# Weights transposed on the host and cast by DMAs, and the first feed-forward product in halves of 256 tokens

**Trace summary.** One profiled execution on the slowest core, in us unless ns is written; L12 is line 12 of the kernel. 1 busy time (PEld: TensorE's weight loads), 2 busy tenths in 40 slices (PEclk: granted clock), 3 DMA queues, 4 the chain that ended last, 5 costly groups with the idle time before them and its releaser, 6 DMA issues.

```text
span 5490.1 us, 40811 instructions; the slowest of 8 cores (5450.0 to 5490.1 us)
## 1 busy us (share of the span) xinstructions
PE 2743.0 (50%) x12765; PEld 1204.6 (22%) x12960; DVE 2544.7 (46%) x2198; ACT 1770.0 (32%) x2562; POOL 498.6 (9%) x570
## 2 busy tenths in 40 slices
PE   3452333323333233342222323898896444488988
PEld 3221111111111111110100112333332222233333
DVE  0108999179994499973999500001101333211010
ACT  2314555135552255531555223211111222212111
POOL 1140111201112011110000010100000000100000
PEclk9786666666666666676665755898897666698989
DMA  8432000510003300015000284422224211323222
GB/s 129 101 47 36 19 20 20 74 64 20 20 19 43 95 20 19 20 20 103 12 12 12 77 153 121 148 85 65 77 81 87 65 60 58 125 79 92 89 66 66
DMA packets 185914, 345.37 MB, mean 63 GB/s; under 512 B 49924, under 2 KB 70532, under 8 KB 184676
## 3 DMA queue, kind: packets, MB, share of 16 engines
q1 hardware_dynamic: 137126, 247.51, 14.6%
q0 software_dynamic: 39360, 86.84, 10.6%
q10 hardware_dynamic: 9216, 8.39, 0.5%
HBM read 301.06 MB, written 71.45 MB: 68 GB/s over the span
## 4 chain that ended last, share of the span: by engine, by line
PE 33%; DVE 28%; DMA 12%; issue 11%; DVEq 7%; ACT 5%; POOL 2%; another core or an unknown queue 1%; ACTq 1%; SPq 0%; POOLq 0%
DVE m_hall L455 16%; PE f_pA L979 9%; PE f_pA L951 8%; DVE m_dBall L448 5%; DVEq L411 4%; DMA m_yfr<-s_yfc 4%; PE f_pA L986 2%; PE a_pA L765 2%; PE m_pB L832 2%; DVEq L459 2%; PE f_pA L956 1%; DMA p_wnat<-W 1%; PE f_pR L765 1%; POOL m_diag L1094 1%
## 5 line engine op out<-in xcount | busy, mean ns | idle before, releaser
L455 DVE TENSOR_TENSOR_SCAN m_hall<-m_dA,carry,m_dBall 128x512 bf16<-128x512 f32 x1024 | 1342.8, 1385 | 11.8 <-issue 11.0
L882 PE MATMUL m_pB<-m_gall,eye 128*128 128x512 bf16 x1018 | 366.1, 537 | 1439.3 <-DVE m_gall L463 1438.8
L665 ACT ACTIVATE m_dA<-m_delta,A_fm 128x512 f32<-128x512 f32 x1024 | 731.9, 721 | 946.5 <-DVE m_hall L455 853.9
L951 PE MATMUL f_pA<-f_xn,f_w 128*128 128x512 bf16 x1992 | 504.8, 394 | 38.5 <-DMA f_w<-s_W1T 35.5
L378 DVE BATCH_NORM_STATS2 stat<-xres 128x6 f32<-128x512 f32 x64 | 44.4, 694 | 1018.7 <-DMA xres<-s_x 825.5
L979 PE MATMUL f_pA<-f_w,f_h 128*128 128x512 bf16 x2000 | 499.5, 413 | 14.7 <-DMA f_vfl<-f_vsb 9.0
L882 PEld LDWEIGHTS m_pB<-m_gall,eye 128*128 128x128 bf16 x1024 | 127.3, 129 | 1666.3 <-issue 1638.2
L505 DVE TENSOR_TENSOR xres<-xres,b_bc 128x1024 f32<-128x1024 f32 x32 | 39.2, 1225 | 754.5 <-PE f_pA L986 754.5
L1094 POOL TENSOR_TENSOR m_diag<-convw_fm,eye 128x1920 bf16<-128x1920 f32 x64 | 237.0, 3703 | 1419.9 <-PE m_pB L832 1361.1
L711 ACT ACTIVATE f_h<-f_pA,b_fm 128x512 bf16<-128x512 f32 x256 | 175.9, 687 | 381.9 <-PE f_pA L956 381.8
L448 DVE TENSOR_TENSOR m_dBall<-m_dxb,m_bcB 128x8192 bf16<-128x8192 bf16 x64 | 283.2, 4425 | 5.9
(11 more groups left out here) (150 smaller groups left out, 3301.3 us busy)
## 6 DMA issues: line engine op xcount, KB each, us to landing
f_w<-s_W1T SPq DMA_DIRECT2D x256, 256.0 KB, 2.7
xres<-s_x SPq DMA_DIRECT2D x96, 512.0 KB, 3.4
s_x<-xres SPq DMA_DIRECT2D x48, 512.0 KB, 2.6
xres<-x SPq DMA_DIRECT2D x32, 512.0 KB, 4.2
m_wz<-s_WinT POOLq DMA_DIRECT2D x64, 256.0 KB, 3.0
m_wzz<-s_WinT SPq DMA_DIRECT2D x64, 256.0 KB, 2.8
m_wouta<-s_WoutT SPq DMA_DIRECT2D x64, 256.0 KB, 2.9
f_w<-s_W2T POOLq DMA_DIRECT2D x64, 256.0 KB, 13.0
```

Source lines behind the costliest of these rows:

```text
L455: e.tensor_tensor_scan(out=hall[:, n, :], data0=dAb[:, n % 2, :], data1=dBx[:, n, :], initial=carry[:, c * 16 + n:c * 16 + n + 1], op0=ALU ...
L665: e.activation(out=dAb[:, n % 2, :], in_=delta[:, sl, :], func=AF.Exp, scale=A_fm[:, c, n:n + 1]).then_inc(m_dA, 1)
L882: m = e.matmul(out=m_pB[:, sl, 0:TQ], lhsT=eye[:, :], rhs=gall[:, n, :], start=(n == 0), stop=(n == 15))
L951: e.matmul(out=f_pA[:, sl, 0:TQ], lhsT=w1s[:, g % 3, k * 128:(k + 1) * 128], rhs=xh[:, k, 0:TQ], start=(k == 0), stop=False)
```

**Timings so far.**

- median of 3 runs (lowest to highest): 5502.2 us (5499.85 to 5540.22)
- the profiled execution, its time: 5491.67 us
- its span on the slowest core (all cores): 5490.1 us (5450.0 to 5490.1)
- busy PE / PEld / DVE / ACT / POOL: 2743.0 / 1204.6 / 2544.7 / 1770.0 / 498.6 us

**Reference program.**

```python
x = x + mamba_block(layernorm(x), ...)   # ED = 2048, N = 16 states, K = 15 taps
x = x + ffn(layernorm(x), ...)
x = x + block_attention(layernorm(x), ...)   # 16 heads, blocks of 64 tokens
x = x + ffn(layernorm(x), ...)

# mamba_block(x): xn = normalised x * gamma + beta
xz = xn @ W_in.T + b_in; xin, z = split(xz)             # 2048 channels each
xc = silu(causal_depthwise_conv15(xin) + conv_b)
dt_low, B, C = split(xc @ W_x.T)                        # 64, 16, 16
delta = softplus(dt_low @ W_dt.T + b_dt)
h = h * exp(delta * A) + delta * B * xc; y = sum_n(h * C)   # scan over tokens
return x + (((y + xc * D) * silu(z)) @ W_out.T + b_out)

# ffn(x): m1, m2 are rank-one products of 16 tokens of x
h = gelu(x @ W1.T + scale * x @ m1.T + b1)              # 4096 wide
return h @ W2.T + scale * h @ m2.T + b2
```

**Patch.** The host hands over all weights of the scan and feed-forward layers already transposed, in f32. Both weight stages and their transposes are gone. In the first quarter the projection's tiles are loaded straight from these inputs with a cast, on GpSimd's queue; beside that, DRAM-to-DRAM DMAs of the same queue write bf16 copies for the later quarters and layers. `beta` is now added when the normalised tokens are evicted, rather than folded into the bias by matmuls. Two of the five barriers go. The first feed-forward product is done in two halves of 256 tokens, each with its own pass over the weight tile, its own PSUM bank and its own GELU. The core of the diff:

```diff
 # scalar_prog, ln_tiles, kind "mamba"
-                                     func=AF.Copy, scale=gam_fm[:, k:k + 1])
+                                     func=AF.Identity,
+                                     scale=gam_fm[:, k:k + 1], bias=bet_fm[:, k:k + 1])
...
 # scalar_prog, ffn
-                    e.wait_ge(g_f1, g + 1)
-                    e.activation(out=hT[:, c, :], in_=f_pA[:, c % 2, 0:TQ], func=AF.Gelu,
-                                 bias=b1_fm[:, c:c + 1]).then_inc(g_h, 1)
+                    for hf in range(2):
+                        e.wait_ge(g_f1, 2 * g + hf + 1)
+                        e.activation(out=hT[:, c, hf * 256:(hf + 1) * 256],
+                                     in_=f_pA[:, c % 2, hf * 512:hf * 512 + 256], func=AF.Gelu,
+                                     bias=b1_fm[:, c:c + 1]).then_inc(g_h, 1)
...
 # tensor_prog, ffn
-                    if g >= 2:
-                        e.wait_ge(g_h, g - 1)
-                    for k in range(8):
-                        e.matmul(out=f_pA[:, sl, 0:TQ], lhsT=w1s[:, g % 3, k * 128:(k + 1) * 128],
-                                 rhs=xh[:, k, 0:TQ], start=(k == 0), stop=False)
+                    for hf in range(2):
+                        if g >= 2:
+                            e.wait_ge(g_h, 2 * (g - 2) + hf + 1)
+                        acc = f_pA[:, sl, hf * 512:hf * 512 + 256]
+                        for k in range(8):
+                            e.matmul(out=acc, lhsT=w1s[:, g % 3, k * 128:(k + 1) * 128],
+                                     rhs=xh[:, k, hf * 256:(hf + 1) * 256], start=(k == 0), stop=False)
+                        if c == 0 and hf == 0:
+                            e.wait_ge(g_ul, 64 * (th + 1))
+                        e.matmul(out=acc,
+                                 lhsT=ev1[0:1, ii * 1024 + (c % 8) * 128:ii * 1024 + (c % 8) * 128 + 128],
+                                 rhs=ufl[0:1, ii * TQ + hf * 256:ii * TQ + (hf + 1) * 256],
+                                 start=False, stop=True).then_inc(g_f1, 1)
...
 # gpsimd_prog
+        def cast(src, dst, i, done):
+            e.dma_start(out=dst[i, :, :], in_=src[i, :, :]).then_inc(done, 16)
 
         def front_staged(h, c):
             if c < 16:
                 if hc(h, c) > 2:
                     e.wait_ge(f_in, hc(h, c) - 2)
-                e.dma_start(out=wz[:, c % 2, :], in_=s_WinT[c, :, :]).then_inc(wx_ld[c % 2], 16)
+                if h == 0:
+                    e.dma_start(out=wz[:, c % 2, :], in_=h_WinT[c, :, :]).then_inc(wx_ld[c % 2], 16)
+                    cast(h_WinT, s_WinT, c, w_inx)
+                else:
+                    if (h, c) == (1, 0):
+                        e.wait_ge(w_inx, 16 * 16)
+                    e.dma_start(out=wz[:, c % 2, :], in_=s_WinT[c, :, :]).then_inc(wx_ld[c % 2], 16)
...
         for h in range(NQ):
             for c in range(17):
                 front_staged(h, c)
+                if h == 0 and c == 2:
+                    e.dma_start(out=WxT[:, :], in_=h_WxT).then_inc(c_xdt, 16)
+                    e.dma_start(out=WdtT[:, :], in_=h_WdtT).then_inc(c_xdt, 16)
+                if h == 1 and c < 16:
+                    if c >= 2:
+                        e.wait_ge(m_zm, c - 1)
+                    e.dma_start(out=wzz[:, c % 2, :], in_=h_WinT[16 + c, :, :]).then_inc(wzf_ld[c % 2], 16)
+                    cast(h_WinT, s_WinT, 16 + c, w_inz)
+                    cast(h_WoutT, s_WoutT, c, w_out)
+                if h == 2 and c < 16:
+                    cast(h_W1T, s_W1T, 2 * c, w_f1)
+                    cast(h_W1T, s_W1T, 2 * c + 1, w_f1)
+                if h == 3 and c < 16:
+                    cast(h_W2T, s_W2T, 2 * c, w_f2)
+                    cast(h_W2T, s_W2T, 2 * c + 1, w_f2)
             front_tail(h)
```

More of the change, by code:

```diff
@@ L35, in build_program @@
     h_gamma = dram("gamma", [D]); h_beta = dram("beta", [D])
-    h_Win = dram("Win", [2 * ED, D]); h_bin = dram("bin", [2 * ED])
+    h_WinT = dram("WinT", [32, 128, 1024]); h_bin = dram("bin", [2 * ED])
     h_convw = dram("convw", [ED, KC]); h_convb = dram("convb", [ED])
-    h_Wx = dram("Wxm", [RDT + 2 * NST, ED])
-    h_Wdt = dram("Wdt", [ED, RDT]); h_bdt = dram("bdt", [ED])
+    h_WxT = dram("i_WxT", [128, 16 * 96])
+    h_WdtT = dram("i_WdtT", [64, ED]); h_bdt = dram("bdt", [ED])
     h_Alog = dram("Alog", [ED, NST]); h_Dp = dram("Dp", [ED])
-    h_Wout = dram("Wout", [D, ED]); h_bout = dram("bout", [D])
+    h_WoutT = dram("WoutT", [16, 128, 1024]); h_bout = dram("bout", [D])
     h_Wq = dram("Wq", [D, D]); h_bq = dram("bq", [D])
@@ L44, in build_program @@
     h_Wv = dram("Wv", [D, D]); h_bv = dram("bv", [D])
-    h_W1 = dram("W1", [HF, D]); h_b1 = dram("b1", [HF])
-    h_W2 = dram("W2", [D, HF]); h_b2 = dram("b2", [D])
+    h_W1T = dram("W1T", [32, 128, 1024]); h_b1 = dram("b1", [HF])
+    h_W2T = dram("W2T", [32, 128, 1024]); h_b2 = dram("b2", [D])
     h_scale = dram("fscale", [1, 1])
@@ L56, in build_program @@
     s_yfc = dram("s_yfc", [16, 128, TQ], BF16, kind="Internal")
-    s_brow = dram("s_brow", [1, 2 * ED], kind="Internal")
     es = contextlib.ExitStack()
@@ L64, in build_program @@
     phase = sem("phase")
[L65 to L68, removed]
+    c_ld = sem("c_ld"); c_carry = sem("c_carry"); c_xdt = sem("c_xdt")
+    w_inx = sem("w_inx"); w_inz = sem("w_inz"); w_out = sem("w_out"); w_f1 = sem("w_f1"); w_f2 = sem("w_f2")
     x_ld = pair("x_ld"); x_free = sem("x_free"); st = sem("st")
     ln_var = sem("ln_var"); ln_sq = sem("ln_sq"); ln_xh = sem("ln_xh"); ln_tr = sem("ln_tr"); ln_ev = sem("ln_ev")
-    wx_ld = pair("wx_ld"); wz_ld = pair("wz_ld")
+    wx_ld = pair("wx_ld"); wz_ld = pair("wz_ld"); wzf_ld = pair("wzf_ld")
     f_in = sem("f_in"); f_xin = sem("f_xin"); f_tail = sem("f_tail"); f_diag = sem("f_diag")
@@ L102, in build_program @@
     gam_fm = sb("gam_fm", [128, 8], F32)
+    bet_fm = sb("bet_fm", [128, 8], F32)
     scale_sb = sb("scale_sb", [1, 1], F32)
@@ L120, in scope @@
                 lambda n, s, d: stack.enter_context(nc.psum_tensor(n, list(s), d)))
[L122 to L132, removed]
     stack, sbt, pst = scope()
@@ L159, in build_program @@
     m_pL = m_pB[:, 2:4, :].rearrange("p a b -> p (a b)").bitcast(BF16)[:, 0:1024]
[L160 to L166, removed]
     stack.close()
@@ L210, in build_program @@
     bc = lambda v: v.rearrange("(o d) -> o d", o=1).broadcast_to((128, D))
-    N_CONST = 14
+    N_CONST = 16
     hc = lambda h, c: h * 16 + c + 1
@@ L248, in sync_prog @@
         e.dma_start(out=gam_fm[:, :], in_=fm(h_gamma), allow_slow_non_contiguous=True).then_inc(c_ld, 16)
+        e.dma_start(out=bet_fm[:, :], in_=fm(h_beta), allow_slow_non_contiguous=True).then_inc(c_ld, 16)
+        e.dma_start(out=bin_fm[:, :], in_=fm(h_bin), allow_slow_non_contiguous=True).then_inc(c_ld, 16)
         e.dma_start(out=A_fm[:, :, :], in_=h_Alog.rearrange("(c p) n -> p c n", p=128)).then_inc(c_ld, 16)
@@ L256, in sync_prog @@
         x_load(row(hx, 1))
[L257 to L269, removed]
         for tt in range(2, NTQ):
@@ L288, in sync_prog @@
             for c in range(16):
-                if hc(h, c) > 2:
+                if h >= 1:
+                    if (h, c) == (1, 0):
+                        e.wait_ge(w_inz, 16 * 16)
                     e.wait_ge(m_zm, hc(h, c) - 2)
-                e.dma_start(out=wzz[:, c % 2, :], in_=s_WinT[16 + c, :, :]).then_inc(wz_ld[c % 2], 16)
+                    e.dma_start(out=wzz[:, c % 2, :], in_=s_WinT[16 + c, :, :]).then_inc(wz_ld[c % 2], 16)
                 if c >= 1:
@@ L299, in sync_prog @@
             e.wait_ge(m_yst[1], 128 * (h + 1))
+            if h == 0:
+                e.wait_ge(w_out, 16 * 16)
             for k in range(16):
@@ L310, in sync_prog @@
         e.wait_ge(st, 16 * stores[0])
[L311 to L319, removed]
+        e.wait_ge(w_f1, 16 * 32)
+        barrier(e, 0)
         def ffn(t, dst):
@@ L327, in ffn @@
                     if g >= 3:
-                        e.wait_ge(g_f1, g - 2)
+                        e.wait_ge(g_f1, 2 * (g - 2))
                     e.dma_start(out=w1s[:, g % 3, :], in_=s_W1T[c, :, :]).then_inc(g_w1[g % 3], 16)
@@ L342, in sync_prog @@
         ffn(0, s_x)
-        barrier(e, 3)
+        barrier(e, 1)
         for h in range(NQ):
@@ L362, in sync_prog @@
             e.wait_ge(st, 16 * stores[0])
-        barrier(e, 4)
+        barrier(e, 2)
         ffn(1, h_out)
@@ L422, in vector_prog @@
         e.memset(carry[:, :], 0.0).then_inc(c_carry, 1)
[L423 to L429, removed]
         e.memset(tail[:, :, :], 0.0)
@@ L488, in vector_prog @@
                 e.sem_inc(x_free, 1)
-        barrier(e, 1)
-        barrier(e, 2)
+        barrier(e, 0)
         def ffn(t):
@@ L566, in ln_tiles @@
                         e.activation(out=dst[:, k, j * 128:(j + 1) * 128],
-                                     in_=psum[:, k * 128:(k + 1) * 128],
-                                     func=AF.Copy, scale=gam_fm[:, k:k + 1])
```

(109 more changed lines are left out.)

**Forecast.** The prediction took the weight stages to lie on the chain of waits, VectorE to bound the channel blocks and TensorE the feed-forward layer. Sum: 5502 - 390 (both stages) + 15 (casts) + 45 (halves) = about 5170 us, range 5090 to 5290.

**Outcome.** Faster: a run takes 6.1% less time than it did.

The changed kernel takes 5184.4 us (median of 4 runs, 5165.1 to 5251.6) beside 5521.2 us (4 runs, 5499.9 to 5652.7) for the kernel before: a ratio of 0.939, 95% interval 0.9311 to 0.947. The forecast of 5170 us was 0.3% low.

What follows compares the result with a forecast made beforehand.

Steps and rivals of the forecast that it cites:

- the first stage gives 177 us less about 5 us of constants: Kernel start: without the first weight stage 177 us leave the chain; constants, put at 5 us, lead straight to the first normalisation.
- the second gives 217 us: Between the scan layer's end and the feed-forward layer: removing the second weight stage takes 217 us off the path.
- the casts cost 15 us in the first quarter: First quarter's projections and scans: weight casts on GpSimd's queue, gate tile no longer fetched two blocks ahead; 15 us allowed.
- the halves cost 45 us: First feed-forward product: halves double matmuls and weight loads, 5 to 15 ns more per matmul, 23 to 69 us, say 45.
- The strongest way to a slower kernel: Feed-forward halves cost 237 ns per 256-column matmul: +507 us, about 5630 us; little weight, chance of slower 0.06.

**Why the prediction was right.**

The main cause of the measured outcome is that two stages which transposed weights, 172 and 217 us long, were on the chain of waits alone, and that the casts in their place run beside scans which VectorE bounds. With the second stage alone taken out, the kernel took 5261.5 us beside 5482.7 to 5512.5 us before, and the way from the last scan to the first feed-forward matmul fell from 350.3 to 132.3 us; with both out and the product undivided it took 5111.0 and 5139.4 us, with a median span 168 us shorter still.

- That the first stage gives 177 us less about 5 us of constants: right. The first normalisation starts 171.9 us earlier.
- That the second gives 217 us: right, 217.2 us.
- That the casts cost 15 us in the first quarter, where the gate's tiles are no longer fetched two blocks ahead: too much. The way to the first scan grew by 2.9 us. TensorE waits 133 us for the gate's tiles, but the quarter's scans take 530.5 us beside 530.0, so that wait lies off the path.
- That the halves cost 45 us: the size was nearly right, 58 us (714 against 656 us for the product's eight passes on cores 4 to 7; the others fell to a granted clock of 0.81 for a part), but the step behind it was wrong, so that the size came near is luck. I gave every 256-column matmul 5 to 15 ns for its weight load. The eight-matmul runs lost almost nothing: 2 x 109 ns for each matmul that took 216 ns. Nearly all of the loss, 198 ns times 256 blocks or 51 us, sits at the one-row matmul of the rank-one term, which the halves do twice: 96 to 102 ns on either side of it, because its weight load and the next one start only after the matmul ahead has streamed. With that matmul done once for both halves, 51 of the 58 us came back; with its row padded by zeros to 128 rows, 99 us did, and the kernel took 5061.4 and 5071.1 us, less than with the undivided product.
- That weight loads hide under the matmuls ahead is also what the Trainium skill says, in "TensorE: Matmul & The Clock Gate", section "Step-by-step: what each phase is for": the next tile's weights load while this tile's matmul runs. The trace agrees for neighbours of 128 rows: loads of 100 ns under matmuls 109 ns apart.
- The Trainium skill, "TensorEngine Tiling (Array Packing)", section "Key Properties", states "Mode switching requires drain", of a change between tilings of the array. That a matmul of one row among matmuls of 128 makes such a change is my reading. The trace agrees in effect, with 198 ns for each one-row matmul between 128-row ones, and none once it has 128 rows.
- The strongest way to a slower kernel took the 237 ns of the 256-column matmuls in the second product as the price of a half, which would have ended near 5630 us. It did not come. I put those 237 ns down to their strided operand, and the trace of the kernel before speaks for that rather than for an exposed weight load. Sixteen of these one-row matmuls follow one another, 227 ns between starts, at a granted clock of 1.0 as at 0.5 (1.2 GHz); the 237 ns come of 3.79 us for sixteen, with the end of the last. Each weight load but the first starts 2 ns behind the start of the matmul ahead and lasts 110 ns (medians), so it hides. What takes 227 ns, where 256 columns read without a stride take 109 at full clock, is the matmul itself. No run changed the stride, so that it is the reason is not shown. One such group, weight loads and matmuls (start us, us, what):

```profile
3572.63 3.29 PEld L986 LDWEIGHTS f_pA<-f_ev,f_vfl 1*128 1x128 bf16 x16 [0.42 <-issue]
3572.64 3.79 PE L986 MATMUL f_pA<-f_ev,f_vfl 1*128 1x256 bf16 x16
```

The terms that were off (12 us too much for the casts, 13 us too little for the halves) nearly cancelled, which is luck. What is left of the difference between 5170 and 5184 us is less than the spread of the runs.

**What to carry to other kernels.**

A stage that only reshapes weights and ends in a barrier is worth its whole length on the chain; casts between DRAM tensors can run free beside a stage that another engine bounds, which the unchanged length of that stage shows (here scans of 529.0 and 530.9 us with 64 casts beside them, 529.1 and 531.0 without). Before cutting a product into more pieces, count what each piece repeats: here not the weight loads of full tiles, but a matmul of a single row. If a sum of few rows sits among matmuls of 128 rows, padding its operands with zero rows can make it as cheap as its neighbours.

**What the runs showed of the hardware.**

At full clock (granted 1.0, 2.4 GHz), a one-row matmul between 128-row matmuls cost 96 ns ahead of it and 102 ns behind it beyond its columns, and 96 and 101 ns at 512 columns; padded to 128 rows it cost its columns alone (109 ns for 256). Not one row alone does this: in the kernel before, the same 96 ns (312 ns between starts where 216 is usual) stand between a 128-row matmul and one of 64 rows, and between a matmul with 4 stationary columns and one with 128. Between one-row matmuls the loads run ahead again, 2 ns behind the start of the matmul ahead. So in these traces it is the change of the stationary tile's shape that keeps a weight load from running ahead; that for 64 rows and for 4 columns no run took it away. 256-column matmuls with a new 128 x 128 weight each followed one another at 109 ns, although a weight load lasts 100 ns, so halving the columns was nearly free.
